# Tables of k and q built ahead of v's projection, the first tile fixed to expert 0 with its weights loaded in the routing, scatter begun in the routing, rows of x turned later

**Trace summary.** The page is one execution under the profiler, slowest core; times in us unless marked ns, Lnnn a source line. Parts: engine busy times, 40 slices in busy tenths (PEclk is TensorE's granted clock), DMA queues, the critical chain, the costliest instruction groups (busy, mean ns, idle before and its releaser), DMA issues. The chain is left out here.

```text
span 1952.5 us, 22186 instructions
## 1 busy us (share of the span) xinstructions
PE 1586.1 (81%) x7269; PEld 1151.5 (59%) x7269; DVE 1192.9 (61%) x2594; ACT 711.7 (36%) x1361; POOL 94.9 (5%) x261
## 2 busy tenths in 40 slices
PE   7999999999899999508700059749999999999998
PEld 3777777777677777403200048646666666666664
DVE  4355455465413677999999936344565555555555
ACT  2333333333244545400000032124555555555552
POOL 0000000000000000002111200030000000000003
PEclk9999999999899999858955559769999999999999
DMA  3211010010025145414100042064335515144104
GB/s 114 78 33 32 16 33 24 25 33 16 0 90 91 54 38 91 84 27 153 43 0 0 0 113 65 1 250 174 135 125 177 195 38 199 67 155 173 38 17 135
DMA packets 116457, 153.06 MB, mean 78 GB/s; under 512 B 47217, under 2 KB 68209, under 8 KB 116369
## 3 DMA queue, kind: packets, MB, share of 16 engines
q1 hardware_dynamic: 110640, 137.81, 23.7%
q0 software_dynamic: 2560, 8.39, 1.3%
q10 hardware_dynamic: 3168, 5.77, 0.8%
HBM read 250.32 MB, written 31.39 MB: 144 GB/s over the span
## 5 line engine op out<-in xcount | busy, mean ns | idle before, releaser
L1686 DVE TENSOR_TENSOR gl<-w_gu,gh 128x2048 fp32r<-128x2048 f32 x138 | 290.8, 2107 | 16.5 <-ACT gh L1621 16.5
L1621 ACT CAST gh<-w_gu 128x2048 fp32r<-128x2048 f32 x138 | 242.2, 1755 | 62.3 <-DMA w_gu<-in_up_proj 52.3
L1576 PE MATMUL bank<-w_d,hT 128*128 128x512 f32 x506 | 245.2, 603 | 13.6 <-ACT hT L1645 13.5
L1553 PE MATMUL bank<-gh,xh 128*128 128x512 f32 (+1 forms) x552 | 219.0, 397 | 10.9 <-DVE xl L1677 9.5
L1719 DVE TENSOR_TENSOR hid<-silu,bank 128x256 f32<-128x256 f32 x138 | 55.1, 399 | 262.9 <-ACT silu L1634 262.9
L1555 PE MATMUL bank<-gh,xl 128*128 128x512 f32 (+1 forms) x552 | 206.8, 375 | 0.0
L1554 PE MATMUL bank<-gl,xh 128*128 128x512 f32 (+1 forms) x552 | 206.6, 374 | 0.0
L1182 PE MATMUL bank<-o_v,xnT 128*128 128x64 f32 x256 | 36.1, 310 | 176.0 <-DMA o_v<-scratch_v_rows 176.0
L1576 PEld LDWEIGHTS bank<-w_d,hT 128*128 128x128 f32 x506 | 92.0, 189 | 88.4 <-issue 56.0
L1182 PEld LDWEIGHTS bank<-o_v,xnT 128*128 128x128 f32 x256 | 35.8, 227 | 176.8 <-DMA o_v<-scratch_v_rows 176.8
L1634 ACT ACTIVATE silu<-bank 128x256 f32<-128x256 f32 x138 | 50.7, 367 | 211.6 <-PE bank L1555 211.4
(11 more groups left out here) (295 smaller groups left out, 3126.0 us busy)
## 6 DMA issues: line engine op xcount, KB each, us to landing
w_gu<-in_gate_proj SPq DMA_DIRECT2D x46, 1024.0 KB
w_gu<-in_up_proj SPq DMA_DIRECT2D x46, 1024.0 KB
w_d<-in_down_proj SPq DMA_DIRECT2D x46, 1024.0 KB
w_gu<-in_gate_proj SPq DMA_DIRECT2D x23, 768.0 KB
w_gu<-in_up_proj SPq DMA_DIRECT2D x23, 768.0 KB
w_d<-in_down_proj SPq DMA_DIRECT2D x23, 768.0 KB
ctx_raw<-in_ctxT SPq DMA_DIRECT2D x32, 385.5 KB, 3.9
scratch_gram<-gram SPq DMA_DIRECT2D x8, 768.0 KB, 3.3
```

The source lines that it names most:

```text
L1553: pe.matmul(bank, xh[s % 2][:, k, :], hi, start=(k == 0), stop=False)
L1576: mm = pe.matmul(bank, hT[n % 2][:, c, :], w_d[:, b * (BLK // P) + c, :], start=(b == 0 and c == 0), stop=(b == NB - 1 and c == cs[-1]))
L1621: nc.scalar.copy(gh[n % RING][:, :, :, 0:bw].rearrange("p k a f -> p (k a) f"), w_gu[:, :, :, b * BLK:b * BLK + bw].rearrange("p k a f -> ...
L1686: nc.vector.tensor_tensor(gl[n % RING][:, :, :, 0:bw].rearrange("p k a f -> p (k a) f"), w_gu[:, :, :, b * BLK:b * BLK + bw].rearrange("p ...
```

**Timings so far.**

| | before |
|---|---|
| median of 3 runs | 1950.63 us (1948.46 to 1951.5) |
| the profiled execution | 1954.27 us |
| its span in the trace | 1952.5 us |
| mean granted TensorE clock | 0.908 |
| busy PE / PEld / DVE / ACT / POOL | 1586.1 / 1151.5 / 1192.9 / 711.7 / 94.9 us |

**Computes.**

```python
x = x + xattn(layernorm(x), ctx_768, mask, Wq, Wkv)
hs = layernorm(x)
q, k, v = (silu(hs @ W + b) for W, b in ...)          # 16 heads of 64; q and k are normalised
# per head and step, for the fast and the slow state, S_f and S_s:
S = decay * S
S = S + beta * outer(k, v - k @ S)
S_fc, S_sc = cap(S_f + rf * S_s), cap(S_s + rf * S_f)  # cap: S / max(1, |S| / 64)
o = fg * (q @ S_fc) + sg * (q @ S_sc)
x = x + (rmsnorm(o) * onorm_w * silu(hs @ Wg + bg)) @ Wo + bo
hs = layernorm(x)
idx, w = top_2(softmax(hs @ router_w)), normalised weights
x = x + sum_r w[r] * ((silu(hs @ gate[idx_r]) * (hs @ up[idx_r])) @ down[idx_r])   # gate, up: 512 x 1408
```

**Change tried.** In `project`, the tables of k and q (four pairs for each tile) are formed before v's projection and get a buffer and a DRAM scratch of their own; v's tables and rows (three pairs for each tile) follow v's projection. `solve(q - 1, rest)` stands between the two evictions, the split moves from 22 to 16, the values' part of `prepare` becomes `with_values`, and ScalarE takes the roots during k's projection. In `route`, expert 0 gets at least one tile, so that tile 0 is always expert 0's; SyncE loads that expert's weights there, and GpSimd issues the scatters as soon as the slots are there. In `experts`, the rows of the next tile are turned at block 4 instead of 2, and the first three weight splits stand before the first tile's x. The first stage's semaphores are cleared and freed at its end.

```diff
-        sem = lambda name: ctx.enter_context(nc.semaphore(name))
+        sem = ctx.enter_context(cleared_semaphores(nc))
...
-        gram = [sb(f"gram{s}", [P, HC, 2, 3, N]) for s in range(2)]
+        gram, gram_v = [sb(f"gram{s}", [P, HC, 2, 2, N]) for s in range(2)], [sb(f"gramv{s}", [P, HC, 2, N]) for s in range(2)]
...
-        PAIRS = 7
+        KQ_PAIRS, V_PAIRS = 4, 3
+        PAIRS = 2 * (KQ_PAIRS + V_PAIRS)
         PJ_BANK = [0, 1, 7]
-        SPLIT = 22
+        SPLIT = 16
...
                 for q in range(SG):
-                    for t in (2 * q, 2 * q + 1):
-                        sp.wait_ge(pair_dve, t * PAIRS + 6)
-                        sp.wait_ge(pair_act, t * PAIRS + 6)
-                        sp.dma_start(d["gram"][t * P:(t + 1) * P, :],
-                                     gram[t % 2][:, :, :, :, :].rearrange("p c a e n -> p (c a e n)")).then_inc(gram_out[t % 2], 16)
-                        sp.wait_ge(pair_dve, (t + 1) * PAIRS)
-                        sp.wait_ge(pair_act, (t + 1) * PAIRS)
-                        sp.dma_start(d["v_rows"][t * P:(t + 1) * P, :], v_row[t % 2][:, :]).then_inc(v_out[t % 2], 16)
+                    tiles = (2 * q, 2 * q + 1)
                     cols = slice(q * QT, (q + 1) * QT)
-                    sp.wait_ge(pj_used, (q + 1) * JOBS)
+                    sp.wait_ge(pj_used, q * JOBS + 2 * HC + 1)
                     sp.wait_ge(qq_used, q + 1)
                     sp.dma_start(d["gates"][0:NG * H, cols], gates[:, :]).then_inc(gates_out, 16)
                     sp.dma_start(d["gates"][NG * H:(NG + 1) * H, cols], qq[:, :]).then_inc(gates_out, 16)
+                    for t in tiles:
+                        sp.wait_ge(pair_dve, kq_pair(t, KQ_PAIRS))
+                        sp.wait_ge(pair_act, kq_pair(t, KQ_PAIRS))
+                        sp.dma_start(d["gram_kq"][t * P:(t + 1) * P, :],
+                                     gram[t % 2][:, :, :, :, :].rearrange("p c a e n -> p (c a e n)")).then_inc(gram_out[t % 2], 16)
                     sp.wait_ge(gates_out, 32 * (q + 1))
                     for s in range(2):
                         sp.wait_ge(gram_out[s], 16 * (q + 1))
                     for i in range(BS):
                         b = q * BS + i
                         rows = slice(i * H, (i + 1) * H)
-                        sp.dma_start(G[rows, q, :, :, :].rearrange("h i e n -> h i (e n)"),
-                                     d["gram"][b * N:(b + 1) * N, :].rearrange("i (h e) -> h i e", h=H)).then_inc(loaded[q], 16)
+                        sp.dma_start(G[rows, q, :, 0:2, :].rearrange("h i e n -> h i (e n)"),
+                                     d["gram_kq"][b * N:(b + 1) * N, :].rearrange("i (h e) -> h i e", h=H)).then_inc(loaded[q], 16)
                         sp.dma_start(gt[rows, q, :, :],
                                      d["gates"].rearrange("(g h) t -> h g t", h=H)[:, :, b * N:(b + 1) * N]).then_inc(loaded[q], 16)
+                    for t in tiles:
+                        sp.wait_ge(pair_dve, v_pair(t, 2))
+                        sp.wait_ge(pair_act, v_pair(t, 2))
+                        sp.dma_start(d["gram_v"][t * P:(t + 1) * P, :],
+                                     gram_v[t % 2][:, :, :, :].rearrange("p c a n -> p (c a n)")).then_inc(gv_out[t % 2], 16)
+                        sp.wait_ge(pair_dve, v_pair(t, V_PAIRS))
+                        sp.wait_ge(pair_act, v_pair(t, V_PAIRS))
+                        sp.dma_start(d["v_rows"][t * P:(t + 1) * P, :], v_row[t % 2][:, :]).then_inc(v_out[t % 2], 16)
+                    for s in range(2):
+                        sp.wait_ge(gv_out[s], 16 * (q + 1))
+                    for i in range(BS):
+                        b = q * BS + i
+                        sp.dma_start(G[i * H:(i + 1) * H, q, :, 2, :],
+                                     d["gram_v"][b * N:(b + 1) * N, :].rearrange("i (h e) -> h i e", h=H)).then_inc(v_loaded[q], 16)
...
+                        if part == 2:
+                            pe.wait_ge(pj_used, q * JOBS + 2 * HC)
+                            kq_products(2 * q)
+                            kq_products(2 * q + 1)
...
                     pe.wait_ge(pj_used, (q + 1) * JOBS)
-                    for t in (2 * q, 2 * q + 1):
-                        tc = tile_cols(t)
-                        for j in range(PAIRS):
-                            m = t * PAIRS + j
-                            if m >= 2:
-                                pe.wait_ge(pair_dve, m - 1)
-                                pe.wait_ge(pair_act, m - 1)
-                            bank = [ps[2 + 2 * (m % 2)], ps[3 + 2 * (m % 2)]]
-                            if j < 4:
-                                for i in range(2):
-                                    for a in range(2):
-                                        rows = slice(a * DK, (a + 1) * DK)
-                                        mm = pe.matmul(bank[a][:, i * 2 * P:(i + 1) * 2 * P], kqT[rows, 2 * j + i, 0, tc],
-                                                       kqT[rows, 2 * j + i, :, tc], start=True, stop=True)
-                            elif j < 6:
-                                for i in range(4):
-                                    for a in range(2):
-                                        rows, c = slice(a * DK, (a + 1) * DK), (j - 4) * 4 + i
-                                        mm = pe.matmul(bank[a][:, i * P:(i + 1) * P], vT[rows, c, tc], vT[rows, c, tc],
-                                                       start=True, stop=True)
-                            else:
-                                for c in range(HC):
-                                    mm = pe.transpose(bank[c // 4][:, (c % 4) * P:(c % 4 + 1) * P], vT[:, c, tc], ident[:, :])
-                            mm.then_inc(pair_done, 1)
...
+                    v_products(2 * q)
+                    v_products(2 * q + 1)
...
                     if q:
-                        act.wait_ge(pair_done, q * 2 * PAIRS)
+                        act.wait_ge(pair_done, (q - 1) * PAIRS + 2 * KQ_PAIRS)
                     n = q * JOBS
                     for part in (0, 1, 3, 2):
-                        if part == 3 and q:
-                            roots(q - 1)
+                        if part == 2:
+                            for t in (2 * q, 2 * q + 1):
+                                for j in range(KQ_PAIRS):
+                                    take_kq(act, nc.scalar.copy, 1, t, j)
+                            if q:
+                                act.wait_ge(pair_done, q * PAIRS)
                         for c in range(HC if part < 3 else 1):
+                            if q and part == 0 and c == 5:
+                                roots(q - 1)
...
+                def with_values(g):
+
+                    dve.wait_ge(v_loaded[g], 16 * BS)
                     dve.wait_ge(masked, 2 * W)
+                    link(tt(cf[:, :, 9], kap[:, :], diag(g, 2), ALU.mult))
...
                 for q in range(SG):
-                    if q >= 2:
-                        solve(q - 2, rest)
                     if q:
                         norms(q - 1)
+                    if q >= 2:
+                        with_values(q - 2)
                     if q:
                         prepare(q - 1)
                         solve(q - 1, first)
@@ -916,12 +964,18 @@
                         dve.wait_ge(gates_out, 32 * q)
                     nc.vector.tensor_copy(qq[:, :], ps[6][0:H, 0:QT]).then_inc(qq_used, 1)
                     for t in (2 * q, 2 * q + 1):
-                        for j in range(PAIRS):
-                            take_pair(dve, nc.vector.tensor_copy, 0, t, j)
-                solve(SG - 2, rest)
+                        for j in range(KQ_PAIRS):
+                            take_kq(dve, nc.vector.tensor_copy, 0, t, j)
+                    if q:
+                        solve(q - 1, rest)
+                    for t in (2 * q, 2 * q + 1):
+                        for j in range(V_PAIRS):
+                            take_v(dve, nc.vector.tensor_copy, 0, t, j)
                 norms(SG - 1)
+                with_values(SG - 2)
                 prepare(SG - 1)
                 solve(SG - 1, range(N - 1, 0, -1))
+                with_values(SG - 1)
...
+def weight_groups():
+
+    return [slice(g * 2 * BLK, min((g + 1) * 2 * BLK, F)) for g in range(-(-F // (2 * BLK)))]
+
+
+def load_first_expert(sp, d, w_gu, w_d, gu_in, d_in):
+
+    groups = weight_groups()
+    for part, g in (("gu", 0), ("gu", 1), ("d", 0), ("gu", 2), ("d", 1), ("d", 2)):
+        cut = groups[g]
+        if part == "gu":
+            for n, src in enumerate(("gate_proj", "up_proj")):
+                sp.dma_start(w_gu[:, :, n, cut], d[src][0:1, :, cut].rearrange("a (k p) f -> p (a k) f", p=P)).then_inc(gu_in[g], 16)
+        else:
+            sp.dma_start(w_d[:, cut.start // P:cut.stop // P, :],
```

(150 more changed lines are left out.)

**After the run.** About level: a run takes 0.45% less time than it did.

| | before | after |
|---|---|---|
| median of 12 runs | 1951.07 us (1948.46 to 1955.09) | 1942.14 us (1941.06 to 1946.95) |
| the profiled execution | 1954.27 us | 1941.19 us |
| its span | 1952.5 us | 1938.8 us |

The ratio after to before is 0.9955 (95% interval 0.9946 to 0.9965): 8.9 us faster, where 18.5 us were forecast. The two traces lie further apart than the medians, since executions of one kernel differ by some us: the profiled execution of before took 3.2 us more than its median, that of after 1.0 us less, and the first projection began at 546.7 to 551.0 us in the traces of this study.

What follows compares the result with a forecast made beforehand. TensorE was taken as busy nearly throughout the projections, with VectorE alone setting the end behind them. Projections 16.5 plus routing and experts 3 less semaphores 1 gave 18.5 us faster, 1932 us, 8 times in 10 within 1920 to 1943.

Steps and rivals of the forecast that it cites:

- The tail: Behind the projections, where VectorE works alone: 23.6 us of group 2's steps leave, about 2 us of value work comes, 21.6 us less.
- Three groups longer: In the projections, v's tables wait for VectorE, so three groups lose about 1.7 us each, 5 us in all.
- Routing and experts: From routing into the first tiles: first product 6.9 us later, 8 us back, perhaps 2 us more; net 3 us faster.
- What the early weights give back: In the experts: TensorE no longer waits for weights, 8 us back; the third tile's wait may shrink by 2 us.
- The first term: First tile of the experts: 3.6 us of idle time and some 4.5 us of lower clock go, 8 us back.
- The second term: Experts: a later wait for the third tile's weights may shrink by 2 us.
- Clearing the semaphores: The new clearing of semaphores and its barrier cost 1 us.
- The later turning: In the experts: turning the next tile's rows later costs nothing.
- The rival that the forecast named: VectorE stalls TensorE 6 to 8 us a group, scatters slow behind weight loads: 1957 us; chance of slower 0.06.

**Why the prediction was right in its direction and wrong in its size.**

The kernel became 8.9 us faster, by a ratio of 0.9955 (0.9946 to 0.9965), because VectorE's work was taken out of the tail behind the projections, the stretch in which VectorE works alone: from the first projection to the recurrence 14.9 us went. The forecast was 18.5 us: 16.5 from the projections, 3 from routing and experts, less 1 for clearing semaphores. The traces add up to 10.5, and 6.7 of the 8.0 us between the two are the routing and the experts.

- **The tail, predicted at 21.6 us less.** The forecast took the last 22 elimination steps of group 2 (23.6 us) out of the stretch in which VectorE works alone, and added some 2 us. The stretch fell from 62.2 to 40.4 us, 21.8 us. Right, and shown: with the sixteen remaining steps put behind v's tables in the last group alone, the kernel took 1957.97 instead of 1942.14 us, and the stage from the first projection to the recurrence 327.7 us, as before the change (327.9), instead of 313.0. With the projections' part of the change alone it took 1937.86 us, so this part carries the whole gain.
- **Three groups longer by 1.7 us each, 5 us.** The mechanism was right, and a cost was missing: they grew by 2.6, 2.9 and 1.5 us, 7.0 in all. The forecast counted VectorE's lateness and not what the wait does to TensorE's clock. TensorE stood still for 2.1 us inside each group. In the third the clock stayed up, and the 1.5 us are near the forecast. In the other two the granted clock fell behind the wait (a mean of 0.66 over 5 us: in part 2.4, in part 1.2 GHz), so that in one of them eight transposes took 1.89 instead of 1.09 us. The Trainium skill, Advanced Engine Details and Errata, section Clock Domains, says that on trn2 the array's clock is gated to 1.2 GHz when idle. The trace agrees in two of the three groups, where the lower level came behind the wait of 2.1 us, and in the third a like wait brought none. With the split moved from 16 to 13 the wait was 0.45 us, the clock stayed at 1.00, the groups lasted 66.1 us, and the kernel took 1936.62 us.
- **Routing and experts, 3 us faster.** This is the step that failed: they became some 4 us slower. With the projections' part alone the kernel took 1937.86 us, with everything 1942.14 us; the ratios to before, 0.9935 (0.9911 to 0.9959) and 0.9955 (0.9946 to 0.9965), overlap in their intervals, so the loss is likely and not certain. In the traces the stretch from the routing's start to the first store is 693.2 us long against 689.5 with the projections' part alone. The forecast knew that sixteen scatters would hold the block's closing barrier, and put the first product 6.9 us later (its own two times, 1309.5 and 1302.78, give 6.7). It came 11.9 us later: 62.9 us behind the routing's start, against 51.0 with the projections' part alone. The barrier opened 18.9 us later than before, not 14.8: the first two scatters took 1.86 and 1.90 us instead of 1 us, while VectorE was building the tables that select the first tile's rows, and the barrier opened only 2.7 us after the last one's row had ended, where behind VectorE's last row it had been 0.5 us. The selection of the first tile's x behind the barrier then took 10.2 us and not 9.5. For GpSimd's rows the Trainium skill, Perfetto Trace Analysis, section DMA Instruction — SWDGE (GPSIMD), says that they end when the descriptors are generated, not when the data have moved. The trace agrees: the last scatter's row ended at 1286.82 us, its data landed at 1288.57, and the barrier opened at 1289.50; whether the barrier waits for the landing is not shown. That the scatters held the barrier is shown: with them issued behind it, the first product came 19.8 us earlier, and the kernel took 1934.06 us.
- **What the early weights give back, 8 us for the first tile and 2 for the third.** The first term was right: from the first product to the first store the time fell by 8.2 us against the run with the projections' part alone, and 8.1 of them are the first tile (31.7 to 23.6 us), which runs at full clock without a gap. With the weights loaded late again the kernel took 1952.34 us, 10.2 more. The second term did not come: the profiled execution of before had a wait for the third tile's weights (2.75 us of TensorE), and the run with the same code of the experts and the new projections had none. That wait was read as a property of the kernel, from one execution.
- **Clearing the semaphores, 1 us.** From the last copy of the layer norm to the first projection it was 0.3 us before and 1.0 us after: 0.7 us.
- **The later turning costs nothing.** Right: with the turning at block 2 again, 1940.10 us, not to be told from 1942.14, and 630.8 against 630.4 us through the experts.

Together, from the traces: 14.9 us from the projections, less 0.7 for the semaphores and 3.7 for routing and experts, which leaves 10.5 us, beside an interval of 6.8 to 10.5 us for the measured difference. The last term is the least sure. From the routing's start to the first store two traces with the old code took 689.5 and 693.8 us (the latter is before's own, with a wait for the third tile's weights), and four with the new code, one of them with the turning at block 2, took 692.8 to 696.1. Where the remaining 1.6 us went was not tried.

The rival that the forecast named, VectorE stalling each group by 6 to 8 us and the scatters slowing each other behind the weight loads, did not come about: the groups grew by 1.5 to 2.9 us, and from the third on the scatters started 1.27 us apart.

**What to carry to other kernels.**

A transfer that is moved ahead of a block's closing barrier must be through with its issuing before the other engines are done there, or it holds the barrier: reckon the whole chain of issues and the drain behind it against what the other engines have left to do there (here 21.8 us of issuing against 5.9 us). When two engines share a stage, give the slower one its work where it idles and keep it out of the other's waits: three elimination steps, 3.9 us, moved into VectorE's 4.6 us of idle time, were worth 5.5 us by the medians and 7.2 us in their stage. A wait that one profiled execution shows once is no safe term of a sum; look whether another trace shows it too.

**What the runs showed that was not expected.**

Behind a wait of 2.1 us of TensorE, between stretches in which it was busy, the granted clock fell in two of three groups (0.66 over 5 us) and not in the third; with the wait cut to 0.45 us it fell in none. The same projections, in the run with the scatters behind the barrier, had a fall in one group alone, and the groups lasted 69.1, 67.8 and 67.8 us. Freeing the barrier moved the wait instead of removing it: SyncE's wait for the scatters also holds the entries for tile 1's weights behind it in its program, though that tile loads none, and TensorE stood still for 6.4 us. The loads of the first expert's weights ran while VectorE and TensorE did the routing, almost without lengthening it: VectorE's slots were known 26.3 us after the routing's start, against 26.0 us before, with one more operation in that chain.

The lengths of the scatters follow VectorE. Of the 128 scatters in the eight traces of this study 109 took 0.96 to 1.16 us and 19 took 1.86 to 3.02 us. Each of the 19 ran for 1 us or more beside an operation of VectorE that builds the selection tables (`hot`) or the low part of the weights (`gl`); of the 109, one did so too. No run moved these operations, so that they are the cause is not shown.
